# Top-1 experts stage of a decoder: other load and store chunks, other counting order, per-group gather and normalisation

## The diff under test

Seven load chunks instead of five, other store pieces, the counts of a group asked of TensorE directly behind its scores, one gather semaphore per group of four sequences, and the norm's last step moved from VectorE to ScalarE with a shift and a scale. Most semaphores of this stage are cleared at the end of the next one, and that stage's at the end of the one behind it, by GpSimd. The first hunks (function signatures, the release of the semaphore stacks) and a repeated block of constants are left out.

```diff
-CUTS0 = (0, 1, 3, 15, 27, SORTED)
+LOADS0 = (0, 1, 2, 4, 8, 15, 27, SORTED)
+CUTS0 = (0, 3, 15, 27, 36, SORTED)
...
-        gathered = [m.sem(f"gathered{k}") for k in range(GROUPS // 2)]
+        gathered = [lasting.sem(f"t1_gathered{k}") for k in range(GROUPS)]
...
-            for k in range(len(CUTS0) - 1):
-                for j in range(CUTS0[k], CUTS0[k + 1]):
+            for k in range(len(LOADS0) - 1):
+                for j in range(LOADS0[k], LOADS0[k + 1]):
...
-                pool.indirect_dma_start(y[:, b, :], None, sorted_y, bass.IndirectOffsetOnAxis(ap=y_row[:, b:b + 1], axis=0)).then_inc(gathered[b // (2 * GB)], 16)
+                pool.indirect_dma_start(y[:, b, :], None, sorted_y, bass.IndirectOffsetOnAxis(ap=y_row[:, b:b + 1], axis=0)).then_inc(gathered[b // GB], 16)
...
+            def take_next(g):
+                act.wait_ge(nx_turned, g + 1)
+                act.activation(nx["xT"][:, g * N:(g + 1) * N], turn_bank[g % 2][:], ACT.Copy).then_inc(nxT_ready, 1)
...
-            for i in range(GROUPS // 2):
-                for p in range(2):
-                    act.wait_ge(var_ready, i * 2 + (p + 1))
-                    act.activation(std[p][:], mv[p][:, 0:GB, 1], ACT.Sqrt, bias=eps[:, 0:1]).then_inc(std_ready, 1)
-                for p in range(2):
-                    g = i * 2 + p
-                    act.wait_ge(nx_turned, g + 1)
-                    act.activation(nx["xT"][:, g * N:(g + 1) * N], turn_bank[g % 2][:], ACT.Copy).then_inc(nxT_ready, 1)
+            for g in range(GROUPS):
+                p = g % 2
+                act.wait_ge(var_ready, g + 1)
+                if g >= 2:
+                    act.wait_ge(shift_ready, g - 1)
+                act.activation(std[p][:], mv[p][:, 0:GB, 1], ACT.Sqrt, bias=eps[:, 0:1]).then_inc(std_ready, 1)
+                act.wait_ge(shift_ready, g + 1)
+                for s in range(GB):
+                    last = act.activation(X[:, g * GB + s, :], res[p][:, s, :], ACT.Identity, bias=shift[p][:, s:s + 1], scale=rstd[p][:, s:s + 1])
+                last.then_inc(x_ready, 1)
+                if g:
+                    take_next(g - 1)
+            take_next(GROUPS - 1)
...
             turn_x(0)
-            for g in range(GROUPS + 1):
+            for g in range(GROUPS):
+                score(g)
                 if g + 1 < GROUPS:
                     turn_x(g + 1)
-                if g < GROUPS:
-                    score(g)
                 if g == 0:
                     pe.wait_ge(consts_ready, 2)
-                if g:
-                    count(g - 1)
+                count(g)
...
             def turn(j):
-                if j in CUTS0:
-                    pe.wait_ge(x_loaded[CUTS0.index(j)], 16 * (CUTS0[CUTS0.index(j) + 1] - j))
+                if j in LOADS0:
+                    k = LOADS0.index(j)
+                    pe.wait_ge(x_loaded[k], 16 * (LOADS0[k + 1] - j))
...
-            for g in range(GROUPS + 1):
-                if g < GROUPS:
-                    choose(g)
-                if g:
-                    assign(g - 1)
+            for g in range(GROUPS):
+                choose(g)
+                assign(g)
...
-            seq = Steps(dve, dve_steps, 2 * (1 + GB + 1))
-            for i in range(GROUPS // 2):
-                dve.wait_ge(gathered[i], 16 * 2 * GB)
-                seq.start_pass(i)
-                for p in range(2):
-                    seq.done(dve.tensor_tensor(res[p][:], group(X, i * 2 + p), group(y, i * 2 + p), ALU.add))
-                    seq.wait()
-                    ln_stats(dve, seq, res[p], stats[p], mv[p], var_ready)
-                for p in range(2):
-                    dve.wait_ge(std_ready, i * 2 + (p + 1))
-                    ln_apply(dve, seq, group(X, i * 2 + p), res[p], mv[p], std[p][:], rstd[p][:]).then_inc(x_ready, 1)
-                seq.end_pass()
+            seq = Steps(dve, dve_steps, 0)
+
+            def shifts(g):
+                p = g % 2
+                dve.wait_ge(std_ready, g + 1)
+                if g >= 2:
+                    dve.wait_ge(x_ready, g - 1)
+                seq.done(dve.reciprocal(rstd[p][:], std[p][:]))
+                seq.wait()
+                dve.scalar_tensor_tensor(shift[p][:], mv[p][:, 0:GB, 0], -1.0, rstd[p][:], ALU.mult, ALU.mult).then_inc(shift_ready, 1)
+
+            for g in range(GROUPS):
+                p = g % 2
+                dve.wait_ge(gathered[g], 16 * GB)
+                if g >= 2:
+                    dve.wait_ge(x_ready, g - 1)
+                seq.done(dve.tensor_tensor(res[p][:], group(X, g), group(y, g), ALU.add))
+                seq.wait()
+                for s in range(GB):
+                    last = dve.bn_stats(stats[p][:, s, :], res[p][:, s, :])
+                seq.done(last)
+                seq.wait()
+                if g >= 2:
+                    dve.wait_ge(shift_ready, g - 1)
+                for s in range(GB):
+                    last = dve.bn_aggr(mv[p][:, s, :], stats[p][:, s, :])
+                last.then_inc(var_ready, 1)
+                if g:
+                    shifts(g - 1)
+            shifts(GROUPS - 1)
...
+            for sem in used:
+                pool.sem_clear(sem)
```

More of the change, by code:

```diff
@@ L880, in weights_3, with top1_experts @@
     weight_over("L0_ffn.proj", proj, a["L0_ffn_expert_proj"].rearrange("e d h -> d e h"))
-def top1_experts(nc, X, w, ident, eps, loaded, n_loads, used, nx, nw, sem_stack, sorted_x, cleared):
+def top1_experts(nc, X, w, ident, eps, loaded, n_loads, used, nx, nw, sem_stack, lasting, sorted_x, cleared):
     with ExitStack() as stack:
@@ L911, in top1_experts @@
         res, stats, mv = xg, m.sb2("stats", [P, GB, 6]), m.sb2("mv", [P, GB + 1, 2])
-        std, rstd = m.sb2("std", [P, GB]), m.sb2("rstd", [P, GB])
+        std, rstd, shift = m.sb2("std", [P, GB]), m.sb2("rstd", [P, GB]), m.sb2("shift", [P, GB])
         consts_ready, w_turned, w_ready = m.sem("consts_ready"), m.sem("w_turned"), m.sem("w_ready")
@@ L916, in top1_experts @@
         chosen_ready, counts_ready, place_ready, tiles_ready, y_row_ready = m.sem("chosen_ready"), m.sem("counts_ready"), m.sem("place_ready"), m.sem("tiles_ready"), m.sem("y_row_ready")
-        scattered = m.sem("scattered")
-        x_loaded, y_stored = [m.sem(f"x_loaded{k}") for k in range(len(CUTS0) - 1)], m.sem("y_stored")
+        scattered = lasting.sem("t1_scattered")
+        x_loaded, y_stored = [m.sem(f"x_loaded{k}") for k in range(len(LOADS0) - 1)], m.sem("y_stored")
         tile_turned, tile_ready, fc_ready = m.sem("tile_turned"), m.sem("tile_ready"), m.sem("fc_ready")
@@ L921, in top1_experts @@
         neg_a_ready, x_ready, nx_turned, nxT_ready, dt_summed = m.sem("neg_a_ready"), m.sem("x_ready"), m.sem("nx_turned"), m.sem("nxT_ready"), m.sem("dt_summed")
-        gathered = [m.sem(f"gathered{k}") for k in range(GROUPS // 2)]
-        var_ready, std_ready, dve_route, dve_steps = m.sem("var_ready"), m.sem("std_ready"), m.sem("dve_route"), m.sem("dve_steps")
+        gathered = [lasting.sem(f"t1_gathered{k}") for k in range(GROUPS)]
+        var_ready, std_ready, shift_ready, dve_route, dve_steps = m.sem("var_ready"), m.sem("std_ready"), m.sem("shift_ready"), m.sem("dve_route"), m.sem("dve_steps")
         block = stack.enter_context(nc.Block())
@@ L1227, in _ @@
                               nw["dt_bias"][:].unsqueeze(1).to_broadcast([P, B, HEADS1]), ALU.add)
+    return m.sems
 INNER = 2 * D
@@ L1246, in weights_4, with state_space @@
     weight("L1_attn.out_w", [P, INNER], a["L1_attn_out_w"])
-def state_space(nc, X, w, ident, eps, loaded, n_loads, start_loads, nx):
+def state_space(nc, X, w, ident, eps, loaded, n_loads, start_loads, nx, sem_stack, used):
     with ExitStack() as stack:
-        m = Memory(nc, stack, "ss_")
+        m = Memory(nc, stack, "ss_", sem_stack)
         bank = m.banks()
@@ L1616, in weights_5, with softmax_attention @@
     weight("L1_xattn.padded", [P, B * S2], row(a["mask_BxS2_bf0"].rearrange("b s -> (b s)")), U8)
-def softmax_attention(nc, X, ctx, w, ident, eps, loaded, n_loads):
+def softmax_attention(nc, X, ctx, w, ident, eps, loaded, n_loads, used):
     with ExitStack() as stack:
@@ L1995, in _ @@
                     residual(g - 1)
+E1, WIDTH1 = 32, 64
+CLUSTERS, MEMBERS = 8, 4
+OPEN = 4
+TOPK, SCALE1 = 8, 2.5
+PAIRS1 = E1 * WIDTH1 // P
+UNITS1 = PAIRS1 + 1
+CHUNK1 = 2 * GB
+AHEAD1, FIRST1, LAG1 = 6, 8, 4
+TAKEN = -2e30
 E1, WIDTH1 = 32, 64
@@ L2556, in decoder @@
                                                                         ("neg_a", [P, HEADS1]), ("xT", [P, B * T]), ("dt", [P, B, HEADS1]))}
-                top1_experts(nc, X, of("L0_ffn"), ident, eps, loaded, n_loads, used, nx, of("L1_attn"), stack, sorted_x, cleared)
-        state_space(nc, X, of("L1_attn"), ident, eps, loaded, n_loads,
-                    lambda sp: load_last(sp, {n: (t[:], s) for n, (t, s) in w.items()}, loaded), nx)
+                second = ExitStack()
```

(8 more changed lines are left out.)

## The computation

```python
def _L0_ffn_ref(x, router_w, expert_fc, expert_proj):
    ...
    logits = jnp.einsum('btd,ed->bte', x, router_w)
    probs = jax.nn.softmax(logits, axis=-1)
    expert_ids = jnp.argmax(probs, axis=-1)
    mask = jax.nn.one_hot(expert_ids, E, dtype=x.dtype)
    h = jnp.einsum('btd,edh->ebth', x, expert_fc)
    h = jnp.square(jax.nn.relu(h))
    out_e = jnp.einsum('ebth,edh->ebtd', h, expert_proj)
    output = jnp.einsum('ebtd,bte->btd', out_e, mask)
    return output
...
x = _layernorm(x + _L0_ffn_ref(x, L0_ffn_router_w, L0_ffn_expert_fc, L0_ffn_expert_proj), axis=-1)
```

## The kernel as it stood

| what | value |
|---|---|
| time, median of 3 runs | 1457.36 us (1455.9 to 1459.4) |
| the profiled execution's own time | 1455.36 us |
| its span | 1453.2 us |
| busy PE / DVE / ACT / POOL, share of span | 83% / 62% / 59% / 50% |
| top-1 stage, first to last instruction | 286.3 to 492.4 us |
| scatters, first and last start | 297.4 and 336.8 us |
| tile loop on PE, first turn to last y copy | 342.1 to 434.3 us |
| gathers, first and last start | 438.7 and 477.7 us |
| granted TensorE clock, 340 to 364 us | 0.50 |
| granted TensorE clock, 364 to 366 us | 1.00 |
| tile loop, one tile at clock 0.50 / 1.00 | 3.8 / 1.9 us |
| fastest store of y, issue to landing | 2.3 us |

### Its profile

One profiled execution on the slowest core, in us unless ns is written; L12 is line 12 of the kernel. 1 busy time (PEld: TensorE's weight loads), 2 busy tenths in 40 slices (PEclk: granted clock), 3 DMA queues, 4 the chain that ended last, 5 costly groups with the idle time before them and its releaser, 6 DMA issues. The chain is left out here.

```text
span 1453.2 us, 23741 instructions
## 1 busy us (share of the span) xinstructions
PE 1210.5 (83%) x7924; PEld 996.3 (69%) x7924; DVE 906.7 (62%) x2071; ACT 861.4 (59%) x1688; POOL 728.0 (50%) x698
## 2 busy tenths in 40 slices
PE   3774898573992588867999999999997899999997
PEld 1333798573992466655778778778786788888885
DVE  3773599571543469862556656666664587777665
ACT  2674998511760468754666666666664555555554
POOL 4431778462007101123557557557564576767665
PEclk9897899755995599986999999999998699999999
DMA  8603940011212400000000000000000244443431
GB/s 149 205 0 112 291 132 2 1 41 55 63 29 63 104 1 1 1 1 0 2 1 1 2 1 2 1 1 1 2 2 1 69 123 128 124 127 124 128 123 58
DMA packets 103834, 82.53 MB, mean 57 GB/s; under 512 B 17273, under 2 KB 82723, under 8 KB 103587
## 3 DMA queue, kind: packets, MB, share of 16 engines
q1 hardware_dynamic: 99458, 76.35, 18.6%
q0 software_dynamic: 2048, 4.20, 1.0%
q10 hardware_dynamic: 2208, 0.47, 0.2%
HBM read 54.38 MB, written 26.61 MB: 56 GB/s over the span
## 5 line engine op out<-in xcount | busy, mean ns | idle before, releaser
L2179 POOL TENSOR_TENSOR t_hidden_part<-t_hidden,t_hidden_part 128x512 fp32r<-128x512 f32 x136 | 175.7, 1293 | 92.9 <-ACT t_hidden_part L2229 92.3
L2249 ACT ACTIVATE t_act_gate<-t_bank 128x512 f32<-128x512 f32 x136 | 81.0, 596 | 99.7 <-PE t_bank L2299 99.7
L2486 DVE TENSOR_TENSOR t_bank<-t_act_gate,t_bank 128x512 f32<-128x512 f32 x128 | 88.9, 694 | 65.5 <-PE t_bank L2299 34.6
L2299 PE MATMUL t_bank<-t_xT_high,t_wT_high 128*128 128x512 f32 x272 | 108.6, 399 | 0.4
L2299 PE MATMUL t_bank<-t_xT_low,t_wT_high 128*128 128x512 f32 x272 | 106.9, 393 | 0.0
L2299 PE MATMUL t_bank<-t_xT_high,t_wT_low 128*128 128x512 f32 x272 | 106.4, 391 | 0.0
L1674 POOL TENSOR_TENSOR L_xattn_Wkv<-L_xattn_Wkv,sa_top 128x960 f32<-128x960 f32 x32 | 57.3, 1791 | 67.8 <-DVE sa_top L1943 67.8
L2493 DVE TENSOR_TENSOR t_hidden<-t_bank,t_combine 128x512 f32<-128x512 f32 x128 | 88.4, 691 | 4.1
L2229 ACT ACTIVATE t_hidden_part<-t_hidden 128x512 fp32r<-128x512 f32 x136 | 84.9, 624 | 7.9 <-DVE t_hidden L2493 7.4
L1743 ACT ACTIVATE sa_kT<-sa_bank,L_xattn_bk 128x480 f32<-128x480 f32 x64 | 42.2, 660 | 75.0 <-PE sa_bank L1815 74.9
L2299 PE MATMUL t_bank<-t_hidden_part,t_wT_high 128*128 128x512 f32 x272 | 86.3, 399 | 0.3 <-POOL t_hidden_part L2179 0.3
(11 more groups left out here) (419 smaller groups left out, 3528.5 us busy)
## 6 DMA issues: line engine op xcount, KB each, us to landing
t_combine<-weights_of SPq DMA_DIRECT2D x256, 128.0 KB, 2.9
sorted_x<-X SPq DMA_DIRECT2D x1, 18880.0 KB, 69.4
t_x_in<-sorted_x SPq DMA_DIRECT2D x39, 64.0 KB, 1.8
sorted_y<-t_y_out SPq DMA_DIRECT2D x3, 768.0 KB, 4.1
X<-in_x SPq DMA_DIRECT2D x4, 512.0 KB, 8.1
L_ffn_fc<-in_L_ffn_expert_fc SPq DMA_DIRECT2D x1, 2048.0 KB
L_ffn_proj<-in_L_ffn_expert_proj SPq DMA_DIRECT2D x1, 2048.0 KB
out<-X SPq DMA_DIRECT2D x8, 256.0 KB, 3.1
```

The lines of the kernel that those rows point to most:

```text
L2179: pool.tensor_tensor(parts[1][u % (LAG1 + 1)][:], hidden[u % 4][:], parts[0][u % (LAG1 + 1)][:], ALU.subtract).then_inc(hidden_ready, 1)
L2249: act.activation(act_gate[u % 2][:], gate_bank[u % 2][:], ACT.Silu).then_inc(act_ready, 1)
L2299: done = pe.matmul(dst[:], weights[k], moving[l], start=(first and n == 0), stop=(last and n == 2))
L2486: dve.tensor_tensor(dst[:], act_gate[u % 2][:], up_bank[u % 2][:], ALU.mult).then_inc(product_ready, 1)
```

## On the chip

The edit saved 1.0% of the run time.

The changed kernel takes 1442.18 us (median of 4 runs, 1439.98 to 1444.71) against 1456.63 us before (median of 4, 1455.5 to 1459.4). The medians differ by 14.45 us, where 12.8 us had been forecast; the ratio is 0.9897, 95% interval 0.9878 to 0.9916. The profiled execution's own time is 1439.98 us, its span 1437.9 us.

A forecast was written before the change was run, and what follows sets the result against it. Bounds taken in turn: GpSimd's scatters, TensorE's tile loop waiting for loads, then gathers. Scatters, loads and clock 11.7, store 1.8, gathers and norm 0.3, less 1 for clears: 12.8 us, so 1444.6 us, range 1440.5 to 1449.5.

The forecast's parts named there:

- Scatters 1.5 us earlier: Routing: counting directly behind the scores starts the first group's placement near 293.1, so all scatters move 1.5 us earlier.
- Slower groups: Routing: each group takes about 4.0 us instead of 3.3, still under the 5.06 us of its four scatters.
- Tile 3 turned 11.2 us earlier: TensorE's tile loop: with seven load chunks it passes tile 3 at about 346.5, 11.2 us earlier, scatters' 1.5 us included.
- The clock rising earlier, 0.5 us: Tile loop: the granted clock should rise near 350, which gives back about 0.5 us more.
- Store, 1.8 us: Last store to first gather: three tiles instead of twelve land near the fastest store's 2.3 us, 1.8 us less.
- Gathers and norm, 0.3 us: End of the stage: gathers keep pace, six groups finish early, the last two meet in series after the last landing; 0.3 us.
- Clearing semaphores, 1 us: Ends of two later stages: clearing some 70 semaphores on GpSimd may cost 1 us.
- The way in which it might have been slower: Tile loop: clock stays at 0.5 for 30 us longer, some 15 us lost, 1460 us; slower by over 0.2%: 0.02.

## Review

### Why the prediction was right

The forecast was 12.8 us, with most of it from the loads, and 14.45 us were measured. The main cause is the load chunk of twelve tiles. TensorE could not turn tile 3 before tile 14 had landed, and stood still 8.6 us; with seven chunks that turn comes 7.8 us instead of 17.6 us after the first load issue. The top-1 stage as a whole fell from 206.35 to 190.47 us. With the old chunks put back in the changed kernel it grows from 190.47 to 200.81 us; with the new chunks and everything else of the stage as before it shrinks from 206.35 to 195.68 us, and the kernel takes 0.9924 of its time (0.9897 to 0.9952). A single cut at tile 8 in the kernel before brings 8.5 us of the stage.

Point by point, with what the prediction had:

- Scatters 1.5 us earlier, because the first group's placement no longer waits behind the second's choice: 1.47 us. Slower groups were forecast not to matter (4.0 us each; they took 4.2), as four scatters take 5.06 us. The first load issue followed the first scatter by 42.7 us in every kernel run.
- Tile 3 turned 11.2 us earlier, the 1.5 us of the scatters included: 9.79 + 1.47 = 11.3 us.
- The clock rising earlier, 0.5 us: mis-sized. The stretch from the turn of tile 3 to the last copy of y fell by 1.54 us. The rise was expected 3.5 us behind that turn, where it had come 6.3 us behind it before; it came after 0.5 us. The forecast's 0.5 us does not follow from its own dates either: 2.8 us less at the lower level, where a tile takes 3.8 us instead of 1.9, come to 1.4 us. By the same price the measured 5.8 us less would have given 2.9 us, not 1.54; why it gave less stays open. In seven profiled kernels the stretch was mostly the longer, the later the clock rose: with the new chunks 0.3, 0.5, 0.5 and 2.4 us behind the turn, and 74.52, 74.75, 74.83 and 75.40 us; with one more cut in the kernel before 3.4 us and 74.96; with the old chunks 4.3 and 6.3 us, and 75.42 and 76.37. How much of the 1.54 us is the chunks' and how much the moment of the rise, these runs do not separate.
- Store, 1.8 us: the last copy of y to the first gather fell by 2.05 us, from 4.68 to 2.63, with three tiles instead of twelve in the last piece: it landed 2.0 us after its issue instead of 4.1. The forecast had taken 2.3 us, the time of a store of one tile.
- Gathers and norm, 0.3 us: 0.80 us in the tail and 0.25 us within the gathers. The mechanism was as told: the shift of each group waits behind the next group's statistics, so two groups are still normalised behind the last landing. The 0.3 us had no working behind it and was too small. With the norm of before put back, 0.8 us are lost and no more.
- Clearing semaphores, 1 us: 1.03 us, all of it at the end of the state space. With the clears moved to the stage's beginning it was gone. The clears at the end of the softmax attention were free. The size is in part luck: the 1 us was stated without a price for a clear and charged some 70 clears at two ends, and 37 at one end cost all of it.

Sum: 1.47 + 9.79 + 1.54 + 2.05 + 0.25 + 0.80 - 1.03 = 14.87 us against 12.8 us forecast. The 2 us between them are the clock's term (1.0), the tail and gathers (0.75) and the store (0.25), all on the same side. The way in which it might have been slower, a clock that stays at its lower level in the tile loop for 30 us longer, did not come: in all four profiled kernels with the new chunks the clock rose 0.3 to 2.4 us behind the turn of tile 3. That the steadier work is the reason was not tested by itself.

On the store, the Trainium skill's "DMA: Bandwidth & Descriptors", section "Anatomy of one DMA — SWDGE (gpsimd) path", counts for a DMA from GpSimd a fixed 2.0 us and bytes over 436 GB/s; the estimate from it, 3.8 us for 768 KB and 2.45 us for 192 KB, saves 1.35 us, where these stores, issued by SyncE, landed in 4.1 and 2.0 us, 2.1 us apart. The measured numbers decide.

What stays open is outside the stage. The softmax attention, untouched, took 466.2 us in the profile of the kernel before and 462.1 us after, with a granted clock of 0.76 and 0.85 over its first 60 us. One profiled execution of each kernel was kept. In those with the semaphore clears at the end of the state space it took 462.1 us (the changed kernel; that with the old load chunks; that with the new load chunks alone) and 464.8 (the changed kernel with the norm of before); in those without, 466.2 (the kernel before, and it with one more cut) and 466.5 (the changed kernel with the clears moved to the stage's beginning). So the place of the clears may make the softmax attention up to 4 us shorter, which nobody had forecast, or single executions differ by chance: the changed kernel's own four times, 1440.0, 1440.5, 1443.9 and 1444.7 us, lie 4 us apart in two pairs. No run separates the two, and up to 4 us of the 14.45 may be of this kind. The top-1 stage's 15.88 us is measured apart from it. The spans' difference of 15.3 us contains the stage's 15.88 us and that 4.1 us, less the clears' 1.03 us, 1.6 us ahead of the stage, 1.8 us in the state space beside the clears and 0.2 us in the last block.

### What to carry to other kernels

When a consumer waits on one semaphore for a run of loads that are issued one by one, price the wait as issue pace times chunk length (here 1.08 to 1.11 us a tile), and cut so that each chunk lands before the consumer gets there: small ones first, growing as a lead builds up. Most of the gain can lie in one cut; here it was 8.5 of 10.7 us. Let the last store before a full wait be small. Put bookkeeping such as semaphore clears where its engine waits anyway: 37 of them in front of a meeting of all engines delayed the next stage by 1.03 us, at the stage's beginning by nothing that the trace shows.

### What the runs showed of the hardware

With the old chunks put back in the changed kernel, the granted clock rose to its higher level, 2.4 GHz, near 348.7 us, 0.4 us before TensorE ran out of tiles, stayed there into the wait for tile 3, and was at its lower level again when work resumed: mean 0.84 over 348 to 353 us with 1.1 us of work in 5, 0.50 from 353 to 362 us. The raise earned by three tiles was spent on a wait. That fits the Trainium skill, "TensorE: Matmul & The Clock Gate", part 1: "the default state is throttled, and activity releases the throttle." In the kernel before, the same three tiles ahead of the same wait raised nothing: 0.50 from 340 to 364 us.

A semaphore clear on GpSimd takes 44 ns in the record, but 37 of them span 2.9 us at the end of the state space in the changed kernel, 78 ns each, and 2.5 us at its beginning in the kernel with the clears moved there, 68 ns each.
